# Two groups of loads, the first input inside the preparation, and convolution taps built by the main program, in a fused two-layer kernel

## The chip, the cores and the metric

The kernel runs as one program on one core of a Trainium2 chip. A core has five engines with instruction streams of their own: TensorE (PE, with its weight loads shown as PEld), VectorE (DVE), ScalarE (ACT), GpSimd (POOL) and SyncE (SP). In this kernel SP does nothing but issue DMA transfers, which run on the core's 16 DMA engines. The engines meet at semaphores only. The metric is the device time of one launch in microseconds; lower is better.

## The reference

The input x is an image batch of 4 x 64 x 64 pixels with 256 channels, float32. Layer 0 is a block with a layer norm, an input projection to 2 x 384 channels, a selective scan in windows of 2 x 2 pixels (forward and backward), a depthwise 3 x 3 convolution followed by a pointwise one, a gate, an output projection and an MLP. Layer 1 is self-attention over the 4096 pixels of each image.

```python
x_norm = layernorm(x) * norm_g + norm_b
x_proj, z = split(x_norm @ in_proj_W)              # 256 -> 384 + 384
windows = window_partition(x_proj, 2)
y_ssm = 0.5 * (scan(windows, fwd) + flip(scan(flip(windows), bwd)))
    # scan: dt = silu((x @ xproj_W)[:48] @ dt_W + dt_b); state = exp(-dt * exp(A_log)) * state + dt * b * x
    #       y = state @ c + x * D, over the 4 pixels of a window, 8 states a channel
y_conv = gelu(depthwise3x3(x_proj, dw_kernel) @ pw_W)
alpha = sigmoid(gate)
y = (alpha * y_ssm + (1 - alpha) * y_conv) * silu(z) @ out_W
x1 = x + y
h2 = layernorm(x1) * norm2_g + norm2_b
x2 = x1 + gelu(h2 @ fuse_W1 + fuse_b1) @ fuse_W2 + fuse_b2
# layer 1
f, g, h = x2 @ Wf + bf, x2 @ Wg + bg, x2 @ Wh + bh
out = gamma * (softmax(g @ f.T) @ h @ Wo + bo) + x2
```

## The kernel before

The program has three parts, one behind the other, each a block of the five instruction streams that all engines leave together: the preparation (`prepare`), layer 0's main program, and layer 1.

**Layer 0's main program** works on 32 tiles of 512 pixels (8 image rows). Each tile has a front (layer norm `ln1`, input projection `inx`/`z`, `proj`, `dt`, convolution, `pw`), a scan of 48 pieces on DVE (`st0` to `st47`) with exponentials on ACT and products on POOL, and a back (`yt`, `out`, `ln2`, `w1`, `w2`, attention inputs `fg` and `v`). Iteration k runs the back of tile k - 1, the scan of tile k and the front of tile k + 1 side by side. The order of the steps on each engine is written out by hand in the tables `PE_ORDER`, `ACT_ORDER`, `DVE_ORDER` and `POOL_ORDER`. The loop over the tiles is unrolled in the program text; a front-only iteration (k = -1) handles tile 0 ahead of everything else. In it DVE does `ln1_stats` (variance statistics of the input tile `xf`), `ln1_mean` (gathering them into `mv`), then, once ACT has taken the square root into `std`, `ln1_rstd` (the reciprocal) and `ln1_shift`. ACT then normalises `xf` in place, PE transposes it, and the projections start. Ahead of `proj` of tile 0, ACT also computes `rates`, the exponentials of the two A_log vectors (`turn_rates`).

SP loads an input tile with six DMAs (`load_front`): four of 128 KB, one for each of the four pixels of a window, and two rows of 64 pixels above and below the tile. `load_back` loads the same pixels again with four DMAs into `xb` for the residual. Both run at the start of the main program for tile 0.

**The preparation** loads the weights and turns some of them. SP issues 33 loads and then 12 small vector loads, and all count on one semaphore, `loaded`; then come two loads of A_log on `rates_loaded`. PE, ACT and DVE all begin with a wait for the whole of `loaded`. POOL meanwhile clears constants and builds the identity (`built`). DVE's list is then:

1. split the bias rows into two parts of lower precision whose sum is the bias (eight instructions on 2 x 1024 and 2 x 768 elements, from `bias_raw`, which lies in the tile `xb`);
2. scale the input projection by the norm's gain (`in_g`, in the tile `q_sb`), round it into `in_w`, take PE's transposed `Wh` (`wh_t`), and spread the bias `bh` (`bh_rep`);
3. wait for PE (`pe_ok` 3), which has by then multiplied `Wh` with `Wo`, the norm's bias with the input projection, and transposed `in_g`; take `in_bias`, `halo_bias` and the transposed `in_g` (in the tile `x_win`);
4. wait for PE again (`pe_ok` 4), which multiplies `in_g` with `xproj_W`; take `proj_bias` and `xproj_w`, and build `eye`, a stacked 32 x 32 identity;
5. build `conv_w`: 27 products of `eye` with a tap, the diagonal weights of the depthwise convolution;
6. some short products (`mix`, `mixed_bias`) and the value weights.

When all engines are through, the main program starts.

Of the kernel before, what the change touches and what calls it, by code (L numbers as in the profile page):

```python
# [32 lines left out]
T = 4  # L33
# [94 lines left out]
def exact(k):  # L128
    return isinstance(k, int)
# [81 lines left out]
def layer0(nc, keep, x, w, f_d, g_d, v_d, xres_d):  # L211
# [3 lines left out]
    with ctx:  # L215
# [87 lines left out]
        rates_loaded = sem("rates_loaded")  # L303
        prepare(nc, w, locals())
# [5 lines left out]
        x_tok = x.rearrange("b (j wr dr) (wc dc) c -> (b j) dr dc wr wc c", wr=ROWS // 2, dr=2, dc=2)  # L310
        x_row = x.rearrange("b h w c -> (b h) w c")

        x_loaded = sem("x_loaded")
# [16 lines left out]
        xb_loaded = sem("xb_loaded")  # L330
# [32 lines left out]
        def _(sp):  # L363
            def load_front(f):
                for t in range(T):
                    sp.dma_start(xf[:, t, :], x_tok[f, t // 2, t % 2]).then_inc(x_loaded, 16)

                above = 0 if exact(f) and f == 0 else ROWS * f - 1
                below = B * H - 1 if exact(f) and f == TILES - 1 else ROWS * f + ROWS
                sp.dma_start(xf[0:W, T, :], x_row[above]).then_inc(x_loaded, 16)  # L370
                sp.dma_start(xf[W:P, T, :], x_row[below]).then_inc(x_loaded, 16)

            def load_back(g):
                for t in range(T):
                    sp.dma_start(xb[:, t, :], x_tok[g, t // 2, t % 2]).then_inc(xb_loaded, 16)

            load_front(0)
            load_back(0)

            def body(k, par, part):  # L380
                g = k - 1
                if part in ("all", "front", "noback") and not (exact(k) and k + 2 > TILES - 1):
                    sp.wait_ge(front_full, front_job(k + 1, "xnth"))
                    load_front(k + 2)
                if part in ("all", "tail", "back"):
# [8 lines left out]
                    if not exact(g) or g < TILES - 1:  # L394
                        sp.wait_ge(res_stored, 16 * (g + 1))
                        sp.wait_ge(back_full, back_job(g, "x1t1"))
                        load_back(g + 1)
# [11 lines left out]
        def _(pe):  # L409
# [3 lines left out]
            def front(step, f, par):  # L413
# [37 lines left out]
                elif kind == "conv":  # L451
# [7 lines left out]
                    dy = CONV_PARTS.index(step)  # L459
                    for dx in range(3):  # L460
# [114 lines left out]
        def _(act):  # L575
# [184 lines left out]
        def _(dve):  # L760
# [162 lines left out]

            iterations(body)


def prepare(nc, w, m):

    ctx = ExitStack()
    with ctx:  # L930
# [13 lines left out]
        bias_raw = m["xb"][0:66, :, :].rearrange("p t c -> p (t c)")  # L944
# [3 lines left out]
        loaded = sem("loaded")  # L948
        built = sem("built")
# [9 lines left out]
        def rows(v):  # L959
# [3 lines left out]
            (in_raw, rows(w["in_proj_W"])),  # L963
            (m["out_w"][:, :, :], rows(w["out_W"])),
            (m["w1"][:, :, :], rows(w["fuse_W1"])), (m["w2"][:, :, :], rows(w["fuse_W2"])),
            (xproj_raw[:, :, 0:64], rows(w["fwd_xproj_W"])), (xproj_raw[:, :, 64:128], rows(w["bwd_xproj_W"])),
            (m["dt_w"][0:RANK, :], w["fwd_dt_W"]), (m["dt_w"][64:64 + RANK, :], w["bwd_dt_W"]),
            (wh[:, :, :], rows(w["Wh"])), (wo[:, :, :], rows(w["Wo"])),
# [14 lines left out]
        for c, v in ((m["g1_c"], w["norm_g"]), (m["b1_c"], w["norm_b"]), (m["g2_c"], w["norm2_g"]),  # L983
                     (m["b2_c"], w["norm2_b"]),
                     (m["df_c"], w["fwd_D"]), (m["db_c"], w["bwd_D"]), (m["gate_c"], w["gate"]),
                     (m["fb1_c"], w["fuse_b1"]), (m["bh_c"], w["bh"])):
            vectors.append((col[:, c[0]:c[-1] + 1], channels(v)))
# [7 lines left out]
        n_loads = len(loads) + len(vectors)  # L995

        with nc.Block() as block:
            @block.sync
            def _(sp):
                for dst, src in loads:  # L1000
                    sp.dma_start(dst, src).then_inc(loaded, 16)
                for dst, src in vectors:
# [4 lines left out]
                sp.wait_ge(loaded, 16 * n_loads)  # L1007

# [22 lines left out]
            def _(act):  # L1031
                act.wait_ge(loaded, 16 * n_loads)
# [45 lines left out]
            def _(dve):  # L1078
                dve.wait_ge(loaded, 16 * n_loads)
                dve.wait_ge(built, 4)  # L1080
# [17 lines left out]
                for kb in range(KB):  # L1098
                    c = m["g1_c"][kb]
                    last = nc.vector.tensor_scalar(in_g[:, kb, :], in_raw[:, kb, :], col[:, c:c + 1], None, ALU.mult)  # L1100
                last.then_inc(split_done, 1)
                dve.wait_ge(split_done, 1)
                nc.vector.tensor_copy(m["in_w"][:, :, :], in_g)
                dve.wait_ge(pe_ok, 1)
                nc.vector.tensor_copy(wh_t[:, :, :].rearrange("p b c -> p (b c)"), ps[0][:, :])
                for jb in range(KB):
                    c = m["bh_c"][jb]
                    last = nc.vector.tensor_scalar(bh_rep[:, jb, :], ones[:, :], col[:, c:c + 1], None, ALU.mult)
                last.then_inc(dve_ok, 1)
# [14 lines left out]
                dve.wait_ge(split_done_dve, 5)  # L1124
# [498 lines left out]
```

## Time and profile before

| | |
|---|---|
| median of 3 runs | 4747.84 us (4744.28 to 4747.96) |
| the profiled execution, its own time | 4750.32 us |
| its span (first to last instruction) | 4747.8 us |
| mean granted TensorE clock | 0.959 of full speed |
| busy, share of the span | PE 90%, DVE 84%, POOL 77%, ACT 70%, PEld 63% |

Times in the profile are microseconds from the first instruction. A row of the timeline is one instruction or a merged run of equal ones: start, length, engine, line, operation, what it writes and reads; in brackets the time that the engine stood idle ahead of it and what ended that. SPq is SP's queue: there the length is that of issuing the DMA, not of the transfer. The granted clock is a share of full speed: 1.00 is 2.4 GHz and 0.50 is 1.2 GHz. The DMA share is the mean busy share of the 16 DMA engines.

### The profile page before, as it was taken

How to read it: one execution, taken by the hardware profiler on the slowest of the kernel's cores; microseconds unless marked ns; L12 is line 12 of the kernel's file. 1: busy time of each engine (PE TensorE's matmuls, PEld its weight loads, DVE VectorE, ACT ScalarE, POOL GpSimd, SP SyncE). 2: the span in 40 equal slices, each digit the busy share in tenths (PEclk: the TensorE clock that was granted, in tenths of full speed). 3: DMA queues.
4: the chain of work that ended last, by engine and by line, in shares of the span. 5: the costliest groups of instructions: out<-in, count | busy, mean ns of one | idle time of the engine just before them, and what ended most of it. 6: DMA issues, size and time to landing. Idle time of an engine off the chain costs nothing. (4 is left out here: it accounts for less than half of the span.)

```text
span 4747.8 us, 77692 instructions
## 1 busy us (share of the span) xinstructions
PE 4274.5 (90%) x23360; PEld 3006.3 (63%) x23360; DVE 3988.9 (84%) x7545; ACT 3334.4 (70%) x5896; POOL 3660.8 (77%) x3476
## 2 busy tenths in 40 slices
PE   3788888888888888888988699999999999999998
PEld 2455555555555555555554478887888788878887
DVE  2999999999999999999999477777777677777775
ACT  3888888888888888888887255555555555555555
POOL 1998989898888989898988167766666666666666
PEclk7899999999999999999999799999999999999999
DMA  2011111110111110101110400031001300040000
GB/s 75 12 49 33 49 33 49 33 49 33 49 33 49 33 49 33 49 33 49 37 44 26 143 13 22 19 87 54 21 17 31 107 20 21 22 119 17 17 21 18
DMA packets 139261, 198.03 MB, mean 42 GB/s; under 512 B 18346, under 2 KB 106388, under 8 KB 138644
## 3 DMA queue, kind: packets, MB, share of 16 engines
q1 hardware_dynamic: 138900, 193.76, 12.9%
q8 instruction: 160, 2.62, 0.2%
q14 instruction: 201, 1.65, 0.1%
HBM read 114.02 MB, written 79.69 MB: 41 GB/s over the span
## 5 line engine op out<-in xcount | busy, mean ns | idle before, releaser
L1270 POOL TENSOR_TENSOR pl<-probs,ph 128x512 fp32r<-128x512 f32 x1024 | 1322.6, 1292 | 645.6 <-PE ps_o L1380 323.2
L731 POOL TENSOR_TENSOR dec<-dt,rates 128x384 f32<-128x384 f32 x1536 | 1494.7, 1001 | 163.1 <-ACT dt L626 99.2
L1473 ACT ACTIVATE ph<-ps_s 128x512 fp32r<-128x512 f32 x1024 | 612.7, 598 | 906.6 <-PE ps_s L1363 906.6
L1485 DVE TENSOR_REDUCE part_max<-ps_m 128x1 f32<-128x512 f32 x1024 | 687.5, 688 | 391.9 <-PE ps_m L1346 391.9
L1372 PE MATMUL ps_o<-ph,vh 128*128 128x512 f32 x2048 | 812.2, 397 | 15.0 <-ACT o_ch L1459 9.6
L1372 PE MATMUL ps_o<-ph,vl 128*128 128x512 f32 x2048 | 805.2, 393 | 0.0
L1514 DVE TENSOR_TENSOR ps_a<-probs,ps_a 128x512 f32<-128x512 f32 x992 | 681.4, 687 | 40.6 <-ACT probs L1475 35.1
L744 POOL TENSOR_TENSOR y_tok<-y_tok,dec 128x384 f32<-128x384 f32 x512 | 512.7, 1001 | 185.8 <-DVE dec L892 150.9
L1380 PE MATMUL ps_o<-pl,vh 128*128 128x512 f32 x2048 | 635.3, 391 | 0.0
L1475 ACT ACTIVATE probs<-ps_s 128x512 f32<-128x512 f32 x1024 | 607.2, 593 | 0.0
L902 DVE SCALAR_TENSOR_TENSOR psS<-u,bc,psS 128x384 f32<-128x384 f32 x1024 | 594.6, 611 | 1.1
L911 DVE SCALAR_TENSOR_TENSOR y_tok<-psS,bc,y_tok 128x384 f32<-128x384 f32 x960 | 554.7, 607 | 4.8 <-DVE y_tok L911 0.5
L1372 PEld LDWEIGHTS ps_o<-ph,vh 128*128 128x128 f32 x2048 | 386.7, 189 | 111.4 <-ACT o_ch L1459 18.2
L1380 PEld LDWEIGHTS ps_o<-pl,vh 128*128 128x128 f32 x2048 | 384.9, 188 | 90.2
L1372 PEld LDWEIGHTS ps_o<-ph,vl 128*128 128x128 f32 x2048 | 387.9, 189 | 82.0
L446 PE MATMUL psF<-xnt,in_w 128*128 128x320 f32 (+1 forms) x1152 | 423.6, 500 | 14.8 <-ACT xp L605 14.8
L696 ACT ACTIVATE dec<-dec 128x768 f32<-128x768 f32 x512 | 427.2, 834 | 0.0
L1363 PE MATMUL ps_s<-gq,f_st 128*128 128x512 f32 x1024 | 408.3, 399 | 3.5 <-issue 1.9
L1346 PE MATMUL ps_m<-f_max,gq 96*128 96x512 f32 x1024 | 385.1, 409 | 21.7 <-DMA gq<-queries_d 18.7
L888 DVE SCALAR_TENSOR_TENSOR psS<-u,bc,psS 128x384 f32<-128x384 f32 x512 | 312.8, 611 | 43.4 <-ACT psS L695 28.7
L475 PE MATMUL psF<-y_ch,pw_w 128*128 128x512 f32 x576 | 319.6, 709 | 4.7 <-DVE r_sb L802 2.4
L892 DVE SCALAR_TENSOR_TENSOR dec<-psS,bc,dec 128x384 f32<-128x384 f32 x512 | 309.7, 605 | 1.1
(164 smaller groups left out, 7280.1 us busy)
## 6 DMA issues: line engine op xcount, KB each, us to landing
values_d<-hid SPq DMA_DIRECT2D x64, 512.0 KB, 4.3
xf<-in_x_dram SPq DMA_DIRECT2D x128, 128.0 KB
xb<-in_x_dram SPq DMA_DIRECT2D x128, 128.0 KB
residual_d<-xb SPq DMA_DIRECT2D x32, 512.0 KB, 2.7
vh<-values_d SPq DMA_DIRECT2D x32, 512.0 KB, 7.2
vl<-values_d SPq DMA_DIRECT2D x32, 512.0 KB, 8.5
res<-residual_d SPq DMA_DIRECT2D x32, 512.0 KB, 3.3
out_dram<-res SPq DMA_DIRECT2D x128, 128.0 KB
```

Source lines behind the costliest of these rows:

```text
L696: nc.scalar.activation(dec[:, q % RING, 1:, :], dec[:, q % RING, 1:, :], ACT.Exp, scale=-1.0).then_inc(exp_ok, 1)
L731: last = nc.gpsimd.tensor_tensor(dec[:, q % RING, j - 1, :], dt[:, par, d, token_of(d, j), :], rates[:, d, n, :], ALU.mult)
L744: nc.gpsimd.tensor_tensor(y_tok[:, par, t, :], y_tok[:, par, t, :], dec[:, q % RING, T - 2, :], ALU.add).then_inc(acc_ok, 1)
L902: nc.vector.scalar_tensor_tensor(s_t, u[:, d, t, :], scalar(q, t, "b"), s_t, ALU.mult, ALU.add).then_inc(state_ok, 1)
L911: nc.vector.scalar_tensor_tensor(y_t, s_t, scalar(q, t, "c"), y_t, ALU.mult, ALU.add).then_inc(state_ok, 1)
L1270: nc.gpsimd.tensor_tensor(pl[:, m % DEPTH, :], probs[:, m % DEPTH, :], ph[:, m % DEPTH, :].bitcast(F32), ALU.subtract).then_inc(pl_ok, 1)
L1372: mm = pe.matmul(ps_o[cb][:, :], v[:, m, cb * P:(cb + 1) * P], ph[:, m % DEPTH, :], start=m == 0 and v is vh, stop=False)
L1380: pe.matmul(ps_o[cb][:, :], vh[:, m, cb * P:(cb + 1) * P], pl[:, m % DEPTH, :], start=False, stop=m == KEYS - 1).then_inc(lo_done[cb], 1)
L1473: nc.scalar.activation(ph[:, m % DEPTH, :], ps_s[m % 2][:, :], ACT.Exp).then_inc(ph_ok, 1)
L1475: nc.scalar.activation(probs[:, m % DEPTH, :], ps_s[m % 2][:, :], ACT.Exp).then_inc(probs_ok, 1)
L1485: nc.vector.tensor_reduce(part_max[:, qt, kc:kc + 1], ps_m[r % 2][:, :], AX.X, ALU.max).then_inc(max_out, 1)
L1514: nc.vector.tensor_tensor(ps_a[:, :], probs[:, m % DEPTH, :], ps_a[:, :], ALU.add).then_inc(acc_ok, 1)
```

## The change

Four things change, all of them in the preparation and at the start of layer 0's main program.

- The loads are put in a new order and in two groups. The first five loads (`in_proj_W`, `Wh`, `Wo`, the two `xproj_W`) and the first four vectors (`norm_g`, `norm_b`, `gate`, `bh`) count on a semaphore of their own, `loaded_first`. PE and ACT wait for these alone; DVE waits for them first and for the others (`loaded`) later.
- The six DMAs of `load_front(0)` are issued by the preparation, between the first group and the second. The main program still issues `load_back(0)`.
- On DVE, item 2 of the list above goes ahead of item 1; the wait for the second group stands between them. `bias_raw` moves from the tile `xb` to the tile `dt`.
- Item 5 (the 27 products for `conv_w`) leaves the preparation. The main program issues `ln1_stats` and `ln1_mean` of tile 0 first, then the 27 products, and then goes on with its table. PE waits for a new semaphore `taps_ok` ahead of tile 0's convolution.

Also ACT waits for both A_log loads ahead of each of its two `rates` instructions.

```diff
+        def load_front(sp, f):
...
-            load_front(0)
-            load_back(0)
+            load_back(sp, 0)
...
+                    if f == 0:
+                        pe.wait_ge(taps_ok, 1)
...
-                    act.wait_ge(rates_loaded, 16 * (d + 1))
+                    act.wait_ge(rates_loaded, 32)
...
+                    if tile == 0 and step in ("ln1_stats", "ln1_mean"):
+                        continue
...
+            front("ln1_stats", 0, 0)
+            front("ln1_mean", 0, 0)
+            for cb in range(CB):
+                for tap in range(9):
+                    last = nc.vector.tensor_scalar(conv_w[:, cb, tap, :], eye[:, :], taps[:, cb, tap:tap + 1], None,
+                                                   ALU.mult)
+            last.then_inc(taps_ok, 1)
             iterations(body)
+FIRST_LOADS, FIRST_VECTORS = 5, 4
...
-        bias_raw = m["xb"][0:66, :, :].rearrange("p t c -> p (t c)")
+        bias_raw = m["dt"][0:66, 0, 0, 0:3, :].rearrange("p t c -> p (t c)")[:, 0:2 * INNER + C]
...
-                for dst, src in loads:
+                for dst, src in loads[:FIRST_LOADS]:
+                    sp.dma_start(dst, src).then_inc(loaded_first, 16)
+                for dst, src in vectors[:FIRST_VECTORS]:
+                    sp.dma_start(dst, src, allow_slow_non_contiguous=True).then_inc(loaded_first, 16)
+                m["load_front"](sp, 0)
+                for dst, src in loads[FIRST_LOADS:]:
                     sp.dma_start(dst, src).then_inc(loaded, 16)
-                for dst, src in vectors:
+                for dst, src in vectors[FIRST_VECTORS:]:
...
             def _(act):
-                act.wait_ge(loaded, 16 * n_loads)
+                act.wait_ge(loaded_first, 16 * n_first)
...
             def _(pe):
                 pe.wait_ge(built, 4)
-                pe.wait_ge(loaded, 16 * n_loads)
+                pe.wait_ge(loaded_first, 16 * n_first)
...
             def _(dve):
+                dve.wait_ge(loaded_first, 16 * n_first)
+                dve.wait_ge(built, 4)
+                for kb in range(KB):
...
+                dve.wait_ge(pe_ok, 1)
+                nc.vector.tensor_copy(wh_t[:, :, :].rearrange("p b c -> p (b c)"), ps[0][:, :])
...
+                last.then_inc(dve_ok, 1)
                 dve.wait_ge(loaded, 16 * n_loads)
-                dve.wait_ge(built, 4)
...
-                for cb in range(CB):
-                    for tap in range(9):
-                        nc.vector.tensor_scalar(m["conv_w"][:, cb, tap, :], m["eye"][:, :],
-                                                m["taps"][:, cb, tap:tap + 1], None, ALU.mult)
```

DVE, the start of the preparation, before (`bias_row` with `xb` is the split of the bias rows, `q_sb` is `in_g`, `hid` is `wh_t` and `bh_rep`):

```order
L1084 CAST bias_row<-xb 2x1024
L1088 TENSOR_TENSOR xb<-xb,bias_row 2x1024
L1092 TENSOR_SCALAR xb<-xb,ident 2x1024
L1096 SCALAR_TENSOR_TENSOR bias_row<-bias_row,ident,xb 2x1024
L1100 TENSOR_SCALAR q_sb<-r_sb,col 128x768 x2
L1103 COPY in_w<-q_sb 128x1536
L1105 COPY hid<-psF 128x512
L1108 TENSOR_SCALAR hid<-ones,col 128x128 x2
L1111 COPY in_bias<-psB 128x6
```

The same place after:

```order
L1103 TENSOR_SCALAR q_sb<-r_sb,col 128x768 x2
L1106 COPY in_w<-q_sb 128x1536
L1108 COPY hid<-psF 128x512
L1111 TENSOR_SCALAR hid<-ones,col 128x128 x2
L1117 CAST bias_row<-dt 2x1024
L1121 TENSOR_TENSOR dt<-dt,bias_row 2x1024
L1125 TENSOR_SCALAR dt<-dt,ident 2x1024
L1129 SCALAR_TENSOR_TENSOR bias_row<-bias_row,ident,dt 2x1024
L1132 COPY in_bias<-psB 128x6
```

The work on the input projection and on `Wh` has gone ahead of the split of the bias rows (each of the four split rows has a 2x768 sister, left out here), so PE's matmuls are released ahead of the split.

DVE, the end of the preparation and the start of the main program, before (`eye` ends item 4, `res_bc` is the last row of the preparation, `stats` to `shift` are `ln1` of tile 0):

```order
L1122 TENSOR_REDUCE eye<-ident 128x32
L1127 TENSOR_SCALAR conv_w<-eye,taps 128x32 x27
L1130 TENSOR_SCALAR mix<-mix 128x3
L1141 TENSOR_SCALAR res_bc<-hid,gamma_sb 128x256
L766 BN_STATS stats<-xf 128x6 x5
L773 BN_AGGR mv<-stats 128x2 x5
L776 RECIPROCAL std<-std 128x5
L779 SCALAR_TENSOR_TENSOR shift<-mv,std 128x5
```

The same place after:

```order
L1143 TENSOR_REDUCE eye<-ident 128x32
L1146 TENSOR_SCALAR mix<-mix 128x3
L1157 TENSOR_SCALAR res_bc<-hid,gamma_sb 128x256
L768 BN_STATS stats<-xf 128x6 x5
L775 BN_AGGR mv<-stats 128x2 x5
L932 TENSOR_SCALAR conv_w<-eye,taps 128x32 x27
L778 RECIPROCAL std<-std 128x5
L781 SCALAR_TENSOR_TENSOR shift<-mv,std 128x5
```

The 27 products have moved from ahead of the end of the preparation to a place between `ln1_mean` and `ln1_rstd` of tile 0.

SP, the first DMAs of the preparation after (before, `r_sb` is followed by `out_w`, and `xf` stands behind all loads, in the main program):

```order
L1015 DMA r_sb<-in_L_conv_in_proj_W_dram 128x2x768
L1015 DMA hid<-in_L_conv_Wh_dram 128x2x256
L1015 DMA hid<-in_L_conv_Wo_dram 128x2x256
L1015 DMA xt<-in_L_conv_fwd_xproj_W_dram 128x3x64
L1015 DMA xt<-in_L_conv_bwd_xproj_W_dram 128x3x64
L1017 DMA col<-in_L_conv_norm_g_dram 128x2x1
L1017 DMA col<-in_L_conv_norm_b_dram 128x2x1
L1017 DMA col<-in_L_conv_gate_dram 128x3x1
L1017 DMA col<-in_L_conv_bh_dram 128x2x1
L312 DMA xf<-in_x_dram 128x1x256 x4
L316 DMA xf<-in_x_dram 64x256
L317 DMA xf<-in_x_dram 64x256
```

Nine loads stand ahead of the input tile now, and the other 36 behind it, in the same queue.

## Rows read from the trace of the kernel before

**Rows 1.** Timeline of DVE in the preparation (start, length; idle before in brackets).

```profile
26.32 1.25 DVE L1084 CAST bias_row<-xb 2x1024 fp32r<-2x1024 f32 x2 [26.32 <-DMA taps<-in_L_conv_dw_kernel_dram]
...
33.52 1.15 DVE L1100 TENSOR_SCALAR q_sb<-r_sb,col 128x768 f32<-128x768 f32 x2
...
45.61 0.17 DVE L1111 COPY in_bias<-psB 128x6 f32<-128x6 f32 x1 [8.96 <-PE psS L1064]
...
51.41 0.16 DVE L1119 COPY proj_bias<-psS 128x1 f32<-128x1 f32 x1 [4.09 <-PE psS L1073]
...
52.22 4.04 DVE L1127 TENSOR_SCALAR conv_w<-eye,taps 128x32 f32<-128x32 f32 x27
56.17 0.16 DVE L1130 TENSOR_SCALAR mix<-mix 128x3 f32<-128x3 f32 x1
```

**Rows 2.** Timeline of SP's queue in the preparation (length: issuing).

```profile
0.76 0.47 SPq L1001 DMA_DIRECT2D r_sb<-in_L_conv_in_proj_W_dram  x1
...
22.04 1.99 SPq L1003 DMA_DIRECT2D taps<-in_L_conv_dw_kernel_dram  x3
24.07 0.65 SPq L1005 DMA_DIRECT2D y_tok<-in_L_conv_fwd_A_log_dram  x1
```

**Rows 3.** Timeline of the main program's start, DVE and ACT.

```profile
58.44 1.28 ACT L579 ACT_TABLE_LOAD   x1 [31.82 <-PEq L997]
...
67.50 1.73 DVE L766 BATCH_NORM_STATS2 stats<-xf 128x6 f32<-128x256 f32 x5 [9.53 <-DMA xf<-in_x_dram]
69.39 0.44 DVE L773 BATCH_NORM_AGGREGATE mv<-stats 128x2 f32<-128x6 f32 x5 [0.15 <-DVE stats L766]
69.86 0.30 ACT L579 ACTIVATE std<-mv,eps 128x5 f32<-128x5 f32 x1 [10.14 <-DVE mv L773]
70.20 0.19 DVE L776 RECIPROCAL std<-std 128x5 f32<-128x5 f32 x1 [0.37 <-ACT std L579]
```

**Rows 4.** Timeline of the main program's start, SP's queue.

```profile
58.45 2.42 SPq L366 DMA_DIRECT2D xf<-in_x_dram  x4
60.91 0.53 SPq L370 DMA_DIRECT2D xf<-in_x_dram  x1
61.48 0.59 SPq L371 DMA_DIRECT2D xf<-in_x_dram  x1
62.11 4.02 SPq L375 DMA_DIRECT2D xb<-in_x_dram  x4
```

**Rows 5.** Stretches: length, busy time of each engine, granted clock, DMA share, GB/s.

```profile
2.00:15.00 13.00, 0.00 (x0) 0.00 (x0) 0.00 (x0) 0.04 (x1) 2.78 (x9) 1.00 0.96 281
15.00:24.00 9.00, 0.00 (x0) 0.00 (x0) 0.00 (x0) 0.00 (x0) 0.00 (x0) 1.00 0.32 25
66.00:68.00 2.00, 0.00 (x0) 0.00 (x0) 0.50 (x2) 0.00 (x0) 0.00 (x0) 0.50 0.27 96
```

**Rows 6.** DMA issues up to 75 us: KB each, us to landing.

```profile
u<-in_L_conv_bwd_A_log_dram SPq DMA_DIRECT2D x1, 1536.0 KB, 10.3
```

**Rows 7.** Timeline, first use of `rates`, POOL's first product, the scan's start.

```profile
78.32 5.74 ACT L688 ACTIVATE rates<-y_tok 128x3072 f32<-128x3072 f32 x1
...
104.35 5.78 POOL L731 TENSOR_TENSOR dec<-dt,rates 128x384 f32<-128x384 f32 x6 [99.15 <-ACT dt L626]
...
115.54 0.62 DVE L888 SCALAR_TENSOR_TENSOR psS<-u,bc,psS 128x384 f32<-128x384 f32 x1 [7.05 <-POOL u L722]
```

**Rows 8.** Stretches with PE busy first, as in rows 5.

```profile
46.00:103.00 57.00, 24.48 (x68) 14.14 (x68) 10.30 (x54) 26.36 (x30) 0.00 (x0) 0.53 0.10 33
104.00:120.00 16.00, 10.51 (x40) 5.83 (x38) 4.88 (x12) 14.40 (x29) 14.21 (x15) 1.00 0.00 1
100.00:300.00 200.00, 160.29 (x1099) 91.93 (x1098) 176.71 (x366) 164.57 (x290) 176.35 (x182) 0.88 0.06 20
```

**Rows 9.** One stretch, DVE alone: length, busy (count), granted clock, DMA.

```profile
300.00:2600.00 2300.00, 2224.09 (x4556) 0.96 0.12 41
```

More of the change, by code:

```diff
@@ L303, in layer0, with load_back @@
         rates_loaded = sem("rates_loaded")
+        x_loaded = sem("x_loaded")
+        xb_loaded = sem("xb_loaded")
+        taps_ok = sem("taps_ok")
+        x_tok = x.rearrange("b (j wr dr) (wc dc) c -> (b j) dr dc wr wc c", wr=ROWS // 2, dr=2, dc=2)
+        x_row = x.rearrange("b h w c -> (b h) w c")
+        def load_front(sp, f):
+            for t in range(T):
+                sp.dma_start(xf[:, t, :], x_tok[f, t // 2, t % 2]).then_inc(x_loaded, 16)
+            above = 0 if f == 0 else ROWS * f - 1
+            below = B * H - 1 if f == TILES - 1 else ROWS * f + ROWS
+            sp.dma_start(xf[0:W, T, :], x_row[above]).then_inc(x_loaded, 16)
+            sp.dma_start(xf[W:P, T, :], x_row[below]).then_inc(x_loaded, 16)
+        def load_back(sp, g):
+            for t in range(T):
+                sp.dma_start(xb[:, t, :], x_tok[g, t // 2, t % 2]).then_inc(xb_loaded, 16)
         prepare(nc, w, locals())
@@ L363, in _ @@
         def _(sp):
[L364 to L375, printed above, removed]
-            load_front(0)
-            load_back(0)
+            load_back(sp, 0)
             def body(k, par, part):
@@ L383, in body @@
                     sp.wait_ge(front_full, front_job(k + 1, "xnth"))
-                    load_front(k + 2)
+                    load_front(sp, k + 2)
                 if part in ("all", "tail", "back"):
@@ L396, in body @@
                         sp.wait_ge(back_full, back_job(g, "x1t1"))
-                        load_back(g + 1)
+                        load_back(sp, g + 1)
                     for i in range(2):
@@ L948, in prepare @@
         loaded = sem("loaded")
+        loaded_first = sem("loaded_first")
         built = sem("built")
@@ L982, in prepare @@
         vectors = []
[L983 to L986, printed above, removed]
+        for c, v in ((m["g1_c"], w["norm_g"]), (m["b1_c"], w["norm_b"]), (m["gate_c"], w["gate"]),
+                     (m["bh_c"], w["bh"]), (m["df_c"], w["fwd_D"]), (m["db_c"], w["bwd_D"]),
+                     (m["g2_c"], w["norm2_g"]), (m["b2_c"], w["norm2_b"]), (m["fb1_c"], w["fuse_b1"])):
             vectors.append((col[:, c[0]:c[-1] + 1], channels(v)))
@@ L994, in prepare @@
             vectors.append((m["taps"][:, cb, :], dw[cb]))
-        n_loads = len(loads) + len(vectors)
+        n_first = FIRST_LOADS + FIRST_VECTORS
+        n_loads = len(loads) + len(vectors) - n_first
         with nc.Block() as block:
@@ L1007, in _ @@
                 sp.wait_ge(loaded, 16 * n_loads)
+                sp.wait_ge(loaded_first, 16 * n_first)
             @block.gpsimd
@@ L1078, in _ @@
             def _(dve):
+                dve.wait_ge(loaded_first, 16 * n_first)
+                dve.wait_ge(built, 4)
+                for kb in range(KB):
+                    c = m["g1_c"][kb]
+                    last = nc.vector.tensor_scalar(in_g[:, kb, :], in_raw[:, kb, :], col[:, c:c + 1], None, ALU.mult)
+                last.then_inc(split_done, 1)
+                dve.wait_ge(split_done, 1)
+                nc.vector.tensor_copy(m["in_w"][:, :, :], in_g)
+                dve.wait_ge(pe_ok, 1)
+                nc.vector.tensor_copy(wh_t[:, :, :].rearrange("p b c -> p (b c)"), ps[0][:, :])
+                for jb in range(KB):
+                    c = m["bh_c"][jb]
+                    last = nc.vector.tensor_scalar(bh_rep[:, jb, :], ones[:, :], col[:, c:c + 1], None, ALU.mult)
+                last.then_inc(dve_ok, 1)
                 dve.wait_ge(loaded, 16 * n_loads)
-                dve.wait_ge(built, 4)
                 pairs = [(m["bias_row"][r0:r0 + 2, 0:n], bias_raw[r0:r0 + 2, 0:n], r0)
@@ L1097, in _ @@
                                                    ALU.mult, ALU.add)
[L1098 to L1109, printed above, removed]
                 dve.wait_ge(pe_ok, 3)
```

12 lines of the change are left out of this document (3 added, 9 removed).

## Prediction

> **What bounds the kernel now.** I read the timeline of DVE over the first 75 us, then SP's queue over the same time, then the DMA share by stretches, and last the stretches of the main program. The reader is to see three things.
>
> First, the start of the program is one serial path. DVE does nothing until the last of 45 loads has landed, at 26.32 us [rows 1]. It then splits the bias rows, does its share of the input projection, stands idle for 8.96 us until PE is through, stands idle for another 4.09 us, builds the taps, and ends the preparation [rows 1]. At 58.45 us SP issues the input of tile 0 [rows 4], and DVE waits 9.53 us for it [rows 3]. Nothing else runs beside these waits.
>
> Second, the main program behind it is bound by DVE: 2224.09 us busy of 2300 [rows 9]. It has a start of its own: from the reciprocal at 70.20 us [rows 3] a chain over ACT, PE and POOL leads to the first product of the scan at 115.54 us [rows 7].
>
> Third, nothing in this chain or behind it hangs on absolute time. Every step waits for a step of the same program, so whatever the reciprocal of tile 0 gains, the whole program should gain, layer 1 included.
>
> So I work out when `ln1_rstd` of tile 0 runs after the change, against 70.20 us before.
>
> **The change part by part.**
>
> *The first group (T1).* 45 issues take from 0.76 to 24.07 us, 0.52 us each, and the last lands 26.32 - 24.07 = 2.25 us after its issue [rows 1, 2]. Nine issues end at 0.76 + 9 x 0.52 = 5.4 us, so T1 is about 8 us. It cannot reach 26.3, when all 45 had landed before. The value hardly matters, as the next step shows.
>
> *Work moved ahead of the second wait.* Before, item 2 on DVE and PE's matmuls behind it take from 33.52 to 45.61 us: 12.09 us [rows 1]. After, they run from T1 to about T1 + 12 = 20 us, while the second group is still being loaded. That hides all of it as long as T1 + 12.09 is no later than the end of the bias split, which comes to 37.2 us below: T1 could be as late as 25 us. Term: -12.09 us. If the cover went, it would cost at most the 8.96 us of idle time in that stretch plus the DVE work, that is, the same 12.09.
>
> *The input of tile 0 in the preparation.* Six issues take from 58.45 to 62.11 us, 3.66 us [rows 4]. They now stand ahead of 36 loads in SP's queue, so the last tap lands later: 26.32 + 3.66 = 29.98 us. Term: +3.66. The bounds: below, 0 (the issues fill time in which the loads behind them would have waited for the DMA engines, which are 0.96 busy up to 15 us [rows 5]); above, +9.05 us, if SP is held until the tile has landed (58.45 to 67.50 [rows 3, 4]). I take 3.66, since the four issues of `xf` themselves took 0.6 us each, as others do, although the transfers then needed until 67.5. Only the four of `xb` behind them took 1.0 us each (4.02 for four), a sign that a full queue slows the issue [rows 4].
>
> What comes with these DMAs speaks against the change. Between 66 and 68 us, with only input pixels under way, the DMA share is 0.27 at 96 GB/s [rows 5]: about four of 16 engines work. Four transfers of 128 KB, 512 KB, at that rate are 5.5 us during which those four engines carry nothing else. The queue has room for it: from 15 to 24 us the share is 0.32 [rows 5], so some 6 of those 9 us are free. That is why I add only the issues.
>
> The Trainium skill, "DMA: Bandwidth & Descriptors", names the reason in two sections: under "Why a DMA increments its semaphore by 16 and not by 1", that a DMA is spread over the largest number of engines up to 16 that divides its slowest dimension on both sides; and under "Queues, rings and completion order", that each engine takes the descriptors of one issuer in their order. By that rule (the share of 0.27 agrees) the weights behind the tile wait on four engines. Were there no room, the last load would land 5.5 us later and not 3.66, a difference of 1.8 us in the end time.
>
> *The wait for the tile.* The tile is issued before 9.1 us (5.4 + 3.66) and needed at about 46 us. At the 9.05 us it took before, even behind a queue that is full until 15 us, it is there by 24. The wait goes: DVE's statistics start with the main program and not 9.05 us later (58.45 to 67.50 [rows 3, 4]). Term: -9.05. `load_back(0)` moves nowhere that matters: its first reader is the back of tile 0, behind the scan.
>
> *The taps.* 27 products leave the preparation, 52.22 to 56.17 us: -3.95 [rows 1]. They come back between `ln1_mean` and `ln1_rstd`, and that is the same path: ACT's square root is ready 0.8 us after the aggregate starts (69.39 to 70.20 [rows 3]), the reciprocal is queued on DVE behind all 27. So +3.95, less the 0.37 us for which DVE waited for ACT there before [rows 3], which the products now cover. Term: -0.37 net. A reader of the diff alone might count 4 us of gain here; there is none. If DVE overlapped nothing, the bound is 0; if the products took less in the new place, -4.3. The convolution that uses them comes long after.
>
> *Waits added.* The wait for both A_log loads: they are issued at about 27.7 us (24.07 + 3.66) and the later one takes 10.3 us [rows 2, 6], so some 39 us; ACT needs them at 78.32 before [rows 7], about 60 after. 0. The wait of PE for `taps_ok`: 0. ACT's table load of 1.28 us at the start of the main program [rows 3] was beside the wait for the tile; now it is beside 2.3 us of statistics. 0.
>
> **The sum**, as a timeline of DVE: second group landed 29.98; bias split 7.20 (26.32 to 33.52), 37.18; `in_bias` up to PE's answer 5.80 (45.61 to 51.41), 42.98; up to the taps 0.81, 43.79; the rest and the change of programs 2.28 (56.17 to 58.45), 46.07; statistics and aggregate 2.33 (67.50 to 69.83), 48.40; taps 3.95, reciprocal at 52.35 [rows 1, 3, 4]. Against 70.20 that is -17.85 us, the same as -12.09 + 3.66 - 9.05 - 0.37.
>
> The profiled execution took 4750.32 us, span 4747.8 and 2.5 around it, so it would take 4732.5. It lies 2.5 us above the median of the runs, 4747.84. I forecast the median: 4747.84 - 17.85 = 4730.0 us.
>
> PE's clock can move this. From 46 to 103 us it is granted 0.53 of full speed (mostly the lower level, 1.2 GHz) and from 104 to 120 the full 2.4 GHz [rows 8]; 24.48 us of PE work lie in the first stretch. A rise that comes earlier or later against the work is worth a few microseconds either way; I allow 4.
>
> **The rivals.**
>
> *A: SP is held by the full queue.* If the loads behind the tile can be issued only once it has landed, the second group is 9.05 and not 3.66 us later, 35.4 us. The gain is 17.85 - 5.39 = 12.5 us: 4735.4. For it: the 1.0 us issues of `xb`. Against it: the free share from 15 to 24 us.
>
> *B: the start of the pipeline gives it back.* Between the reciprocal and the first product of the scan lie 45.3 us of ACT, PE and POOL work. If a part of that chain was waiting for something that does not move with it, or the first tiles were paced differently, more than half the gain would be gone: 4741 to 4748, no change that can be told. Against it: POOL's first product at 104.35 was released by ACT's `dt` [rows 7], which is inside the chain. The case that the moved loads do nothing at all (the second group late enough to swallow item 2's cover) belongs here too.
>
> *C: slower, by PE's clock in the first tiles.* From 100 to 300 us PE is 160.29 us busy at a granted clock of 0.88 [rows 8]. At 0.50 the same work is 160.29 x 0.88 / 0.50 = 282 us, 82 more than the stretch has: 4730 + 82 = 4812. It decides once it eats PE's 40 us of slack there and the gain: 58 us of lost PE time, that is, about 76 of those 160 us at the lower level. For it: the change shortens the pause ahead of the main program and shifts what PE did before it. Against it: PE's order in the main program does not change, and it was at the lower level already when tile 0 started.
>
> **How the numbers follow.** Forecast (within 4 us of 4730.0) 0.62; A 0.18; B 0.10; C 0.04; a gain of more than 22 us, from the clock, 0.06. A measurement of this kernel can tell some 0.2%, 9.5 us, from no change: the border lies at 4738.3. Faster takes the forecast, A and the larger gain: 0.86. Same is B: 0.10. Slower is C: 0.04. The range runs from 4724 (6 us of clock) to 4740, which takes in A with the same allowance; it leaves out most of B, C and part of the larger gain, less than 2 in 10.
>
> **What would show it.** In the changed profile: DVE's first instruction near 8 us; a wait on DVE that ends near 30 us on a load of the taps, and no wait for PE ahead of `in_bias`; the main program's start near 46 us; no wait for `xf` ahead of the statistics; 27 products of 4 us between aggregate and reciprocal, the latter near 52 us; the scan's first product near 98 us (115.54 - 17.85). If that product comes at 98 and the time does not fall by 15 us or more, the loss lies behind it, and B or C was right. If DVE's second wait ends past 33 us, it was A.

## The result, and the profile after

The changed kernel takes 4728.73 us, the median of 7 runs (4725.85 to 4735.86), against 4747.84 us before (7 runs, 4744.17 to 4753.15). The ratio is 0.9962 with a 95% interval of 0.9951 to 0.9973: 19.1 us less, 0.4%. The forecast was 4730.0 us, 17.85 less. The profiled execution took 4731.53 us with a span of 4728.7.

The rows of DVE's timeline that answer to [rows 1] and [rows 3], from the changed kernel (start, length, operation; idle before in brackets):

```profile
9.20 1.15 DVE L1103 TENSOR_SCALAR q_sb<-r_sb,col 128x768 f32<-128x768 f32 x2 [9.20 <-DMA col<-in_L_conv_bh_dram]
...
30.23 1.24 DVE L1117 CAST bias_row<-dt 2x1024 fp32r<-2x1024 f32 x2 [17.90 <-DMA taps<-in_L_conv_dw_kernel_dram]
...
37.44 0.17 DVE L1132 COPY in_bias<-psB 128x6 f32<-128x6 f32 x1
...
43.23 0.16 DVE L1140 COPY proj_bias<-psS 128x1 f32<-128x1 f32 x1 [4.09 <-PE psS L1093]
...
46.25 1.73 DVE L768 BATCH_NORM_STATS2 stats<-xf 128x6 f32<-128x256 f32 x5 [0.53 <-PEq L1011]
48.14 0.45 DVE L775 BATCH_NORM_AGGREGATE mv<-stats 128x2 f32<-128x6 f32 x5 [0.15 <-DVE stats L768]
48.50 4.00 DVE L932 TENSOR_SCALAR conv_w<-eye,taps 128x32 f32<-128x32 f32 x27
...
52.42 0.18 DVE L778 RECIPROCAL std<-std 128x5 f32<-128x5 f32 x1
```

The reader is to see four things. The wait of 8.96 us ahead of `in_bias` has lost its bracket: PE had been done since 21 us, and from the start of the split to `in_bias` it is 7.21 us instead of 19.29. The wait for the tile ahead of the statistics is gone, and what stands there is the change of programs, 0.53 us. One wait has grown a new form: 17.90 us for the second group, in the middle of the preparation. And the 27 products stand between the aggregate and the reciprocal, with no idle time on either side. The reciprocal runs at 52.42 us, 17.78 ahead of [rows 3].

SP's queue in the changed kernel, answering to [rows 2] and [rows 4] (length: issuing):

```profile
6.28 2.50 SPq L312 DMA_DIRECT2D xf<-in_x_dram  x4
8.83 0.56 SPq L316 DMA_DIRECT2D xf<-in_x_dram  x1
...
16.50 5.53 SPq L1020 DMA_DIRECT2D pw_w<-in_L_conv_pw_W_dram  x12
...
26.11 2.15 SPq L1022 DMA_DIRECT2D taps<-in_L_conv_dw_kernel_dram  x3
```

The tile's four large issues take 0.6 us each, and the loads behind them are issued at the old pace: the twelve of `pw_w` take 5.53 us in both kernels. The taps, issued from 22.04 before, start at 26.11, 4.07 us later.

The gain grows behind the reciprocal and shrinks again later. The scan's first product, which stood at 115.54 us [rows 7], runs at

```profile
94.72 0.62 DVE L890 SCALAR_TENSOR_TENSOR psS<-u,bc,psS 128x384 f32<-128x384 f32 x1 [6.35 <-POOL u L724]
```

which is 20.82 us earlier. Tile after tile the distance stays: the residual of tile 1 is stored at

```profile
330.14 0.34 SPq L387 DMA_DIRECT2D residual_d<-xb  x1
```

before and at

```profile
309.46 0.33 SPq L387 DMA_DIRECT2D residual_d<-xb  x1
```

after, 20.68 us apart. Layer 1's first DMA, before and after, is 22.2 us apart:

```profile
2673.01 0.36 SPq L1283 DMA_DIRECT2D f_max<-keys_d  x1
```

```profile
2650.84 0.35 SPq L1299 DMA_DIRECT2D f_max<-keys_d  x1
```

From there to the end it is 2074.8 us before and 2077.9 after. So layer 1, which the change does not touch, was 3 us longer in this execution; over all the profiles below this last stretch lies between 2074 and 2081 us and does not go with the reciprocal.

### The profile page after: what moved, and what is told of

It reads as the page before. It is cut to its first block and busy times, and to the rows that moved or that the text cites. A ratio compares the mean times of both kernels' runs of the same rounds, so it can differ in the third digit from the quotient of the medians.

```text
span 4728.7 us, 77693 instructions
## 1 busy us (share of the span) xinstructions
PE 4259.0 (90%) x23360; PEld 2999.6 (63%) x23360; DVE 4032.8 (85%) x7545; ACT 3331.4 (70%) x5896; POOL 3662.7 (77%) x3476
## 5 line engine op out<-in xcount | busy, mean ns | idle before, releaser
L1530 DVE TENSOR_TENSOR ps_a<-probs,ps_a 128x512 f32<-128x512 f32 x992 | 681.3, 687 | 40.9 <-ACT probs L1491 35.4
L446 PEld LDWEIGHTS psF<-xnt,in_w 128*128 128x128 f32 x1152 | 211.0, 194 | 156.7 <-issue 83.7
```

What stands on the lines that cost most here:

```text
L446: mm = pe.matmul(outs, wts[:, kb, :], src[:, kb], start=kb == 0, stop=kb == KB - 1)
L1530: nc.vector.tensor_tensor(ps_a[:, :], probs[:, m % DEPTH, :], ps_a[:, :], ALU.add).then_inc(acc_ok, 1)
```

## The experiments

The theory was that the time is the moment of tile 0's reciprocal plus a constant, and that the reciprocal is set by one serial path whose terms can be moved one by one. The rivals were that a part of the change carries the whole gain, that the tile's DMAs cost more than their issues, and that PE's clock, not the path, made the last 3 us. "Second group" in the text is the start of the instruction that waits for the second group of loads.

**The products back in the preparation.**

```diff
                 nc.vector.tensor_reduce(m["eye"][:, :], ...).then_inc(split_done_dve, 1)
+                dve.wait_ge(split_done_dve, 5)
+                for cb in range(CB):
+                    for tap in range(9):
+                        nc.vector.tensor_scalar(m["conv_w"][:, cb, tap, :], ...)
...
-            for cb in range(CB):
-                for tap in range(9):
-                    last = nc.vector.tensor_scalar(conv_w[:, cb, tap, :], ...)
-            last.then_inc(taps_ok, 1)
```

> The changed kernel with the 27 tap products put back into the preparation, behind `eye`; everything else stays. Theory (the products only changed places on one serial path): the main program starts 3.95 us later (46.2 becomes 50.2 us), the reciprocal of tile 0 runs at 52.8 instead of 52.42 us, and the time stays within 0.4 us of the changed kernel, apart from the clock. Rival (taking the products out of the preparation is worth their 4 us): reciprocal at 56.4, time 4 us longer.

DVE in this run:

```profile
50.99 1.73 DVE L766 BATCH_NORM_STATS2 stats<-xf 128x6 f32<-128x256 f32 x5 [0.92 <-PEq L1004]
53.69 0.19 DVE L776 RECIPROCAL std<-std 128x5 f32<-128x5 f32 x1 [0.37 <-ACT std L579]
```

The reciprocal is 1.27 us later than in the changed kernel, not 4. Of that, 0.29 is that the loads landed later in this execution. Counted from the start of `proj_bias` (43.52 here, 43.23 in the changed kernel) it is 0.98 us later, and most of that is two waits: the 0.37 us of waiting for ACT is back, and the change of programs takes 0.92 instead of 0.53 us. The timing was less clear: 4731.87 us (ratio to before 0.9968, 0.9954 to 0.9982), 3.1 us above the changed kernel's median. So both were timed once more, side by side.

> The changed kernel again, timed beside the next run on one chip. Theory: about 4729 us; reciprocal of tile 0 between 52.4 and 53; the scan's first product 42 to 47 us behind it, by when PE's clock rises.

> The changed kernel with the 27 tap products back in the preparation, again, since its first timing (4731.9 us against 4728.7) lay between theory and rival. Theory (moving the products alone is worth at most 1.3 us: the reciprocal was at 53.69 and 52.42 us in the two profiles): median within 2 us of the run before this one. Rival (it is worth their 4 us): 3 us longer or more.

Measured: 4730.97 us (ratio 0.9964, 0.9951 to 0.9978) for the changed kernel and 4733.72 us (0.9963, 0.9949 to 0.9977) with the products in the preparation, with the reciprocal at 51.91 and 53.15. The first of these lies 0.5 us ahead of the expected band: the loads landed 0.2 us earlier than in the first profile, and the wait for PE was 3.79 instead of 4.09 us. The medians differ by 2.75 us, between the bounds of theory and rival, and the two ratios to before are equal within 0.0001. The timing cannot tell 1.3 from 4 us. The profile can: in two pairs of executions the reciprocal moved by 1.27 and 1.24 us, and counted from `proj_bias` by 0.98 and 0.99.

**The products behind `ln1_shift`.**

```diff
-                    if tile == 0 and step in ("ln1_stats", "ln1_mean"):
+                    if tile == 0 and step in ("ln1_stats", "ln1_mean", "ln1_rstd", "ln1_shift"):
...
             front("ln1_mean", 0, 0)
+            front("ln1_rstd", 0, 0)
+            front("ln1_shift", 0, 0)
             for cb in range(CB):
```

> The changed kernel with the 27 tap products issued behind `ln1_shift` of tile 0 instead of ahead of `ln1_rstd`. Theory: DVE stands idle for 34 us behind `ln1_shift`, so the products cost nothing there; the reciprocal runs at 48.9 instead of 52.42 us and the time falls by 3.5 us, to about 4725. Rival (the reciprocal is not on the path, PE's clock or POOL sets the start of the scan): the reciprocal comes earlier, but the scan's first product stays where it is.

```profile
48.41 0.19 DVE L778 RECIPROCAL std<-std 128x5 f32<-128x5 f32 x1 [0.37 <-ACT std L581]
48.72 4.04 DVE L934 TENSOR_SCALAR conv_w<-eye,taps 128x32 f32<-128x32 f32 x27
93.78 0.62 DVE L890 SCALAR_TENSOR_TENSOR psS<-u,bc,psS 128x384 f32<-128x384 f32 x1 [7.04 <-POOL u L724]
```

The reciprocal is 4.01 us earlier; 0.54 of it is that the main program started earlier in this execution, and 3.5 that the products no longer stand in the way (from the first statistics to the reciprocal it is 2.70 instead of 6.17 us). The median is 4725.11 us (ratio 0.9950, 0.9934 to 0.9967), 3.6 below the changed kernel. In the profiled execution the scan's first product gained only 0.94 us: it came 45.4 us behind the reciprocal instead of 42.3, with the clock's rise 33.5 us behind it instead of 25.4. That is the part of the rival that was true: PE's clock shares in the start of the scan.

**The tile behind the second group.**

```diff
-                m["load_front"](sp, 0)
                 for dst, src in loads[FIRST_LOADS:]:
...
+                m["load_front"](sp, 0)
                 for raw, v in ((m["y_tok"], w["fwd_A_log"]), ...
```

> The changed kernel with the six DMAs of the input tile issued behind the second group and ahead of the A_log loads. Theory (the tile costs the second group its six issues, 3.66 us, and nothing more): the second wait ends at 26.5 instead of 30.23 us, the tile has still landed by 42.5 when the main program starts, the reciprocal runs at 48.7, the time falls by 3.7 us. Rival from the engines (the tile holds four of the 16 DMA engines for 5.5 us): the second wait ends 5.5 us earlier or more, at 24.7 or below. Rival from the A_log loads: the tile, now under way beside 3 MB of them, lands past 42.5 and DVE waits for it.

```profile
22.39 2.12 SPq L1021 DMA_DIRECT2D taps<-in_L_conv_dw_kernel_dram  x3
```

```profile
27.41 1.24 DVE L1117 CAST bias_row<-dt 2x1024 fp32r<-2x1024 f32 x2 [15.02 <-DMA taps<-in_L_conv_dw_kernel_dram]
...
43.44 1.74 DVE L768 BATCH_NORM_STATS2 stats<-xf 128x6 f32<-128x256 f32 x5 [0.53 <-PEq L1011]
```

The second group starts its work at 27.41 us, 2.8 earlier, where 3.7 were expected; the tile was there in time. The four-engine rival (24.7 or below) is refuted: the tile ahead of the second group costs it less than the 5.5 us for which it holds its engines. The Trainium skill, "DMA: Bandwidth & Descriptors", section "Why a DMA increments its semaphore by 16 and not by 1", puts a transfer on the largest number of engines up to 16 that divides the slowest dimension of both sides, which for the tile's four rows of windows and 128 partitions gives four; the share of 0.27 [rows 5] agrees. SP began to issue the taps 3.72 us earlier than in the changed kernel (22.39 instead of 26.11), all of the six issues, but DVE's wait ended 5.0 us behind that and not 4.1: this is the missing 0.9 us. With the tile alone, below, where the tile also follows the taps, that stretch is 4.9 us; in the profiles without the tile behind the taps it lies between 3.9 and 4.7. That the taps share their engines with the tile behind them is the likely reason; it was not taken apart. The reciprocal ran at 49.60 us (48.7 expected). The median is 4727.35 us (ratio 0.9954, 0.9937 to 0.9970), 1.4 below the changed kernel's, where 3.7 were expected; the four single times span 8 us, so the medians cannot tell the two.

**The groups without the tile.**

```diff
-                m["load_front"](sp, 0)
...
+            load_front(sp, 0)
             load_back(sp, 0)
```

> The changed kernel with the input tile loaded by the main program again, as before the change; the two groups, DVE's order and the moved products stay. Theory: the second wait ends at 26.5, the main program starts at 42.5, DVE waits about 9 us for the tile, and the reciprocal runs behind the products at 57.9 us: 12.3 us ahead of the kernel before (70.20) and 5.5 behind the changed one (52.42); time about 4735. Rival (the groups alone give little, the tile's load gives the rest): reciprocal past 62 us.

```profile
26.17 1.24 DVE L1117 CAST bias_row<-dt 2x1024 fp32r<-2x1024 f32 x2 [13.70 <-DMA taps<-in_L_conv_dw_kernel_dram]
...
50.66 1.73 DVE L769 BATCH_NORM_STATS2 stats<-xf 128x6 f32<-128x256 f32 x5 [9.18 <-DMA xf<-in_x_dram]
...
56.83 0.18 DVE L779 RECIPROCAL std<-std 128x5 f32<-128x5 f32 x1
```

The reciprocal is 13.37 us ahead of the kernel before (12.3 expected; this execution's loads landed 0.3 us earlier than the sum had them, and its waits for PE and for the tile were 0.2 and 0.35 us shorter than before), and the time 4734.93 us (ratio 0.9971, 0.9960 to 0.9982), against an expected 4735. The rival is refuted: the groups carry two thirds of the gain.

**The tile alone.** The kernel before, with the tile loaded behind the 45 loads:

```diff
-            load_front(0)
             load_back(0)
...
-                    act.wait_ge(rates_loaded, 16 * (d + 1))
+                    act.wait_ge(rates_loaded, 32)
...
+                m["load_front"](sp, 0)
                 for raw, v in ((m["y_tok"], w["fwd_A_log"]), ...
```

> The kernel before, with one edit: the input tile of tile 0 is loaded in the preparation, behind all 45 loads and ahead of the A_log loads (ACT then waits for both A_log loads). Theory: the wait for the loads still ends at 26.3 us, the main program starts at 58.5, the wait of 9.5 us for the tile is gone, the reciprocal runs at 61.2 instead of 70.20 us: 9.05 us less, 4738.8. With 12.3 us from the groups alone and 3.66 us lost by the six issues ahead of the second group that makes the 17.8 us of the whole change. Rival (the two parts share a gain): more than 9.05 us here.

```profile
59.19 1.73 DVE L765 BATCH_NORM_STATS2 stats<-xf 128x6 f32<-128x256 f32 x5 [0.92 <-PEq L996]
61.88 0.19 DVE L775 RECIPROCAL std<-std 128x5 f32<-128x5 f32 x1 [0.37 <-ACT std L578]
```

The reciprocal gains 8.32 us (9.05 expected; the loads landed 0.5 us later here), the time 7.2: 4740.55 us (ratio 0.9985, 0.9976 to 0.9994). The rival, a gain that the two parts share, is refuted: 13.4 and 8.3 us, less the 4.1 us that the tile's place costs the second group, make 17.6 us, and the whole change moved the reciprocal by 17.8.

**PE's clock: both kernels once more.**

> The changed kernel once more, for PE's clock. In its first profile the clock rose for good at 77.8 us, 25.4 us behind the reciprocal, and the scan's first product came 42.3 us behind the reciprocal; before the change it rose 33.4 us behind the reciprocal and the scan began 45.3 us behind it. Theory (the rise falls differently from one execution to the next): the two distances differ from 25.4 and 42.3 here, anywhere between 42 and 46 for the second. Rival (the new order makes the clock rise earlier): 25.4 and 42.3 again, within 0.5.

> The kernel before once more, for PE's clock. Theory (the rise falls differently from one execution to the next): the scan's first product lies another distance than 45.3 us behind the reciprocal, between 42 and 46. Rival (the order of the work sets it): 45.3 again, within 0.5. Reciprocal at 70.2 us by both.

The scan's first product in the changed kernel's second profile, and the stretches in which the clock rises (length, PE busy, PEld, DVE, ACT, POOL, granted clock, DMA share, GB/s) in its first and second:

```profile
100.03 0.62 DVE L890 SCALAR_TENSOR_TENSOR psS<-u,bc,psS 128x384 f32<-128x384 f32 x1 [6.87 <-POOL u L724]
```

```profile
77.00:78.00 1.00, 1.00 (x6) 0.67 (x6) 0.00 (x0) 0.97 (x3) 0.00 (x0) 0.58 0.00 0
78.00:79.00 1.00, 0.44 (x4) 0.00 (x0) 0.00 (x0) 0.77 (x3) 0.00 (x0) 1.00 0.00 0
```

```profile
89.00:90.00 1.00, 1.00 (x3) 0.61 (x3) 0.00 (x0) 1.00 (x3) 1.00 (x3) 0.51 0.00 0
90.00:91.00 1.00, 1.00 (x8) 0.79 (x8) 0.00 (x0) 0.55 (x2) 1.00 (x3) 1.00 0.00 0
```

Ahead of the scan the clock rises twice; the rise meant here is the second. In the first profile PE is granted 2.4 GHz from about 64 to 68 us, then 1.2 GHz, and 2.4 GHz again from 77.8 us; in the second it is granted it from about 66 to 69.5 and again from 90.0. The reciprocals are at 52.42 and 52.97, and the scan followed 42.30 and 47.06 us behind them. The distance thus differs by 4.8 us within one program, and 47.06 lies outside the band that I had set. The single times were 4731.53 and 4739.47 us, the spans 4728.7 and 4737.6: of these 8.9 us, 0.55 is the reciprocal's, 4.76 lies ahead of the scan and 3.5 in layer 1. The kernel before repeated its 45.3 us (115.08 less 69.76), as the rival had it. Over all 14 profiles the distance is 42.0 to 42.7 us in ten (rise 24 to 27 us behind the reciprocal), 45.3 to 45.4 in three (33.3 to 33.5) and 47.06 in one (37.0). Shown: the distance goes with the rise, and the order of the work does not fix it. Open: whether the kernel before reaches 42 as often as the changed one; its two profiles are too few.

**Further along the same path.** Three edits: products behind `ln1_shift`, tile behind the second group, and, shown here, the split of the bias rows with its wait moved behind `eye`.

```diff
-                dve.wait_ge(loaded, 16 * n_loads)
-                pairs = [(m["bias_row"][r0:r0 + 2, 0:n], bias_raw[r0:r0 + 2, 0:n], r0)
...
                 dve.wait_ge(pe_ok, 3)
                 nc.vector.tensor_copy(m["in_bias"][:, :], psB[0][:, 0:2 * CB]).then_inc(split_done_dve, 1)
...
+                dve.wait_ge(loaded, 16 * n_loads)
+                pairs = [(m["bias_row"][r0:r0 + 2, 0:n], bias_raw[r0:r0 + 2, 0:n], r0)
...
                 dve.wait_ge(act_ok, 1)
```

> The changed kernel with three edits: the products behind `ln1_shift` of tile 0, the tile's six DMAs behind the second group, and the split of the bias rows, with the wait for the second group, moved behind `eye`, so that `in_bias`, `x_win`, PE's second answer, `xproj_w` and `eye` run during the loading. Theory: second wait ends at 26.5 us, split 7.2, the rest 2.3, main program at 36, statistics 2.3, reciprocal at 38.9 us, 13.5 ahead of the changed kernel and 31.3 ahead of the kernel before; time about 4715. Rival (the A_log loads and the tile are now needed so early that they are late): DVE waits for the tile past 36 us, or ACT waits for the A_log loads ahead of `rates`, and the gain is under 10 us.

```profile
28.05 1.24 DVE L1133 CAST bias_row<-dt 2x1024 fp32r<-2x1024 f32 x2
...
40.29 0.19 DVE L778 RECIPROCAL std<-std 128x5 f32<-128x5 f32 x1 [0.37 <-ACT std L581]
```

4715.34 us (ratio 0.9933, 0.9920 to 0.9947). The rival of late loads did not show: neither the tile nor the A_log loads were waited for (ACT's `rates` start at 48.41 us, straight behind its table load). The reciprocal came 1.4 us later than expected, and the first row says why: the split has no bracket. It did not wait for the loads; DVE reached it late, since the path now began at the first group (9.30 us) and led over PE. So the next step was to fill DVE's waits for PE with the split, which needs its five loads in the first group. Against the changed kernel, beside the products behind `ln1_shift`:

```diff
-                loads.append((bias_raw[r0:r0 + 2, ...
+                loads.insert(5, (bias_raw[r0:r0 + 2, ...
...
-FIRST_LOADS, FIRST_VECTORS = 5, 4
+FIRST_LOADS, FIRST_VECTORS = 10, 4
...
-                dve.wait_ge(loaded, 16 * n_loads)
                 pairs = [(m["bias_row"][r0:r0 + 2, 0:n], bias_raw[r0:r0 + 2, 0:n], r0)
...
+                dve.wait_ge(loaded, 16 * n_loads)
                 dve.wait_ge(act_ok, 1)
```

> The changed kernel with three edits: the products behind `ln1_shift` of tile 0; the five loads of bias rows in the first group, so that DVE splits the bias rows straight behind `bh_rep`, while it would wait for PE; the wait for the second group moved behind `eye`. The tile's DMAs stay between the groups. Theory: first group landed at 10.7 us (five issues more), PE's second answer taken at 28.8, `eye` ends at 29.5, the second group has landed at 30.3, main program at 33, reciprocal at 35.6 us, 4.7 ahead of e6_all (40.29) and 16.8 ahead of the changed kernel; time about 4711. Rival (the A_log loads come too late for `rates`, which now is due near 44 us): ACT waits for them and the gain over e6_all is under 2 us.

> The kernel of e6_all again, timed beside e11_more on one chip: about 4715 us, reciprocal at 40.3 us.

Waits on DVE in the run with the split while PE works, and its reciprocal (waiting instruction, what ended it: us, times, longest):

```profile
DVE q_sb L1105 <- DMA col<-in_L_conv_bh_dram: 9.8, 1, 9.8
DVE proj_bias L1141 <- PE psS L1095: 4.1, 1, 4.1
DVE in_bias L1133 <- PE psS L1086: 2.1, 1, 2.1
DVE mix L1148 <- DMA taps<-in_L_conv_dw_kernel_dram: 1.5, 1, 1.5
```

```profile
35.18 0.19 DVE L778 RECIPROCAL std<-std 128x5 f32<-128x5 f32 x1 [0.37 <-ACT std L581]
```

4711.97 us (ratio 0.9922, 0.9909 to 0.9936), 6.3 us below the repeated run of the version before it on the same chip (4718.32, ratio 0.9932, 0.9919 to 0.9946; reciprocal at 39.89) and 19.0 below the changed kernel there (4730.97). The 17.90 us that the changed kernel waits for its second group have become 1.5. ACT's `rates` start at 43.29 us, again straight behind the table load, so the rival is refuted.

The theory in one table. The last column is the median less the reciprocal in the profile; it spans 5.5 us while the reciprocal spans 35. The second value of each pair and the last row were timed on another chip, beside a kernel before of 4750.37 us, 2.5 more than in the first row. The two single executions of the clock experiment have no median and are left out; there the difference is 4686.5 us (changed) and 4683.1 (before).

| kernel | reciprocal | median | difference |
|---|---|---|---|
| before | 70.20 | 4747.84 | 4677.6 |
| tile alone | 61.88 | 4740.55 | 4678.7 |
| groups without the tile | 56.83 | 4734.93 | 4678.1 |
| products in the preparation, twice | 53.69, 53.15 | 4731.87, 4733.72 | 4678.2, 4680.6 |
| changed, twice | 52.42, 51.91 | 4728.73, 4730.97 | 4676.3, 4679.1 |
| tile behind the second group | 49.60 | 4727.35 | 4677.8 |
| products behind `ln1_shift` | 48.41 | 4725.11 | 4676.7 |
| three edits, twice | 40.29, 39.89 | 4715.34, 4718.32 | 4675.1, 4678.4 |
| split while PE works | 35.18 | 4711.97 | 4676.8 |

## Why the prediction was right

- **Serial start, whole gain kept.** Right. Whatever the reciprocal gained came out at the end to within the table's 5.5 us, over a range of 35 us.
- **First group at about 8 us.** It landed at 9.20; it had room until 25, so nothing came of it.
- **Work ahead of the second wait, -12.09.** Right: from the start of the split to `in_bias` it is 7.21 us instead of 19.29, 12.08 less.
- **Issues of the tile, +3.66.** Measured 30.23 less 26.32, 3.9, or 4.1 against the groups without the tile (26.17); over the six profiles with the changed kernel's loads the wait ended at 29.7 to 30.8. Rival A needed 35.4 and fell.
- **Tile in time, -9.05.** Right; alone it was worth 8.3 on the reciprocal, or 8.8 counted from the landing of the loads.
- **No gain from moving the products.** Right in kind, but the sum had 0.37 us and the two pairs of profiles gave 0.98 and 0.99, of which 0.39 is a shorter change of programs. In their place the products cost 3.5 us, as the move behind `ln1_shift` showed.
- **The reciprocal at 52.35.** It ran at 52.42, and at 51.91 and 52.97 in two more executions. The path was right; an agreement to 0.07 us is closer than one execution can promise.
- **The scan's first product near 98.** This one missed: 94.72, since the clock rose 25.4 us behind the reciprocal and not 33.4. The allowance of 4 us for the clock was the right size for the spread (42.0 to 47.1) but the step had been put at the value of one profile, which proved to be one of three.
- **Rivals B and C.** From the scan's start to layer 1 it takes 2557.5 us before and 2556.1 after: nothing was given back there, and the tiles were not slowed. Over all 14 profiles that stretch takes 2555.5 to 2557.5 us. The granted clock from 100 to 300 us was 0.90, against 0.88 before [rows 8].
- **The total.** 4730.0 against a median of 4728.73. In the two profiled executions the gain was 17.8 us at the reciprocal, 20.8 at the scan's start, 22.2 at layer 1's first DMA and 19.1 at the end: an early rise of the clock gave 3 us and a longer layer 1 took 3 back. That the forecast lies within 1.3 us is in this part luck.

## What to carry to other kernels

A preparation in which all engines wait for the last of many loads is a serial path, and here each of its microseconds counted once in the end, in a kernel of 4.7 ms. Order the loads by first use, and place work that needs few of them ahead of the wait for the rest; then look at the order of one engine's list again, since an instruction put between a result and its only reader keeps nearly its full price (3.5 of 3.9 us for the products). One profile places such a path to about 1 us (51.9 to 53.0 for the changed kernel's reciprocal) where the times scatter by ten; but where a clock rises inside it, take several profiles before a distance is read as a constant.

## What the runs showed of the hardware

Two things were not expected. The first is the clock's rise, told above: the same program in two executions, 25.4 and 37.0 us behind the same instruction.

The second is in DVE's busy time. In layer 0's steady stretch (300 to 2600 us) two short groups read so before and after (busy, mean ns of one | idle before):

```profile
L862 DVE TENSOR_SCALAR y_tok<-u,direct 128x384 f32<-128x384 f32 x58 | 31.8, 548 | 0.0
L791 DVE TENSOR_TENSOR bcm<-bc 128x32 f32<-128x32 f32 x29 | 6.0, 205 | 26.4 <-ACT bc L614 26.4
```

```profile
L864 DVE TENSOR_SCALAR y_tok<-u,direct 128x384 f32<-128x384 f32 x58 | 54.5, 939 | 0.0
L793 DVE TENSOR_TENSOR bcm<-bc 128x32 f32<-128x32 f32 x29 | 24.1, 832 | 15.0 <-ACT bc L616 15.0
```

The same instructions take 1.7 and 4 times as long, part of the idle time is gone, and DVE is busy for 4032.8 instead of 3988.9 us in the whole span; yet the tile's period is 78.5 us in both. The order of the program does not choose between the two patterns. The kernel with the products in the preparation was profiled twice; its first execution read 933 ns for the `y_tok` group, its second

```profile
L862 DVE TENSOR_SCALAR y_tok<-u,direct 128x384 f32<-128x384 f32 x58 | 32.6, 563 | 0.0
```

Of the 14 profiles five read low (548 to 563 ns: both of the kernel before, the products behind `ln1_shift`, the groups without the tile, and this one) and nine high (926 to 939).

One `bcm` product before and one after, with POOL's instruction of the same moment, show what the length holds:

```profile
1043.10 1.00 POOL L744 TENSOR_TENSOR y_tok<-y_tok,dec 128x384 f32<-128x384 f32 x1
1043.99 0.19 DVE L791 TENSOR_TENSOR bcm<-bc 128x32 f32<-128x32 f32 x1 [0.92 <-ACT bc L614]
```

```profile
1022.42 1.00 POOL L746 TENSOR_TENSOR y_tok<-y_tok,dec 128x384 f32<-128x384 f32 x1
1022.66 0.81 DVE L793 TENSOR_TENSOR bcm<-bc 128x32 f32<-128x32 f32 x1 [0.56 <-ACT bc L616]
```

Both products end just behind POOL's instruction, by 0.08 and 0.05 us; the long one only started earlier in it. This holds throughout: in every one of the 14 profiles, each `bcm` product between 300 and 2600 us starts inside an instruction of POOL and ends 0.04 to 0.10 us behind its end. At the median POOL has 0.11 us left when the product starts before the change, and 0.78 after. The products of the `y_tok` group end 0.21 to 0.27 us behind POOL's instruction, all but one of the 58 in the changed kernel's first profile. So the recorded busy time of these instructions holds a wait for POOL, and the pattern is the place in POOL's instruction at which DVE arrives. No run took POOL's instructions away, so this is read from the rows and not tested.

A higher busy share of an engine on the path is thus no sign of more work. From the scan's first product to layer 1 the five low profiles take 2556.1 to 2557.5 us and the nine high ones 2555.5 to 2556.5. What picks the pattern stays open.
